# Softmax denominators as four 32-column tiles: a transformer layer on eight Trainium2 cores

## Chip, cores and metric

The kernel runs on the eight cores of one Trainium2 chip. Each core computes one sequence of 4096 tokens by itself; the cores exchange nothing. The metric is the device time of the slowest core, in microseconds (us).

## What is computed

One layer of a transformer with the normalization behind each part, for 8 sequences of 4096 tokens and 1024 features:

```
h = 16                                             # heads of 64
q, k, v = split_heads(x @ Wq + bq), split_heads(x @ Wk + bk), split_heads(x @ Wv + bv)
pattern = einsum('bhid,bhjd->bhij', k, q) / 8
prob = softmax(pattern, axis=-2)                   # over the keys
out = einsum('bhis,bhid->bhsd', prob, v)           # reference: query index s, key index i
x = layernorm(x + concat(out) @ Wo + bo)
x = layernorm(x + gelu(x @ w1 + b1) @ w2 + b2)     # 1024 -> 4096 -> 1024
```

Each query thus has a sum of exponentials over 4096 keys for each head (the denominator), by which its weighted sum of values is divided.

## The kernel before, in words

A recorder (`Tracer`) collects the instructions of each engine in program order with their semaphore waits, and writes them out at the end as five streams. PE, ACT, DVE, SP and POOL each work through their own stream in that order; on ACT and DVE every operation also waits for the one before it.

**Stage A** (the first 750 us or so) transposes x, casts the weights, and computes Q, K and V into DRAM. K is shifted by the mean key.

**Stage B** is the rest. It loops over eight chunks of 512 queries (`qc`), in each over eight pairs of heads (`p`), in each over 32 key tiles of 128 keys (`kc`). Four small functions record the work of one key tile, always for both heads of the pair:

- `scores(kc)` (line 796): two matmuls, one for each head, on 64 rows of the array each (row tiles), into `ps_s[kc % 2]`, 128 keys x 1024.
- `do_exp(kc)` (line 809): one ACT operation, exponential of 128 x 1024 from PSUM to `es_sb[kc % 2]`. It waits until the buffer's last reader is done (`es_free`) and for the scores.
- `pv(kc)` (line 819): two matmuls with 64 columns each (column tiles), values as weights, accumulated over the key tiles into `ps_o`: head 0 in partitions 0 to 63, head 1 in 64 to 127. At key tile 0 it waits for `norm_done`, the copy of `ps_o` of the pair before.
- `denom(kc)` (line 831): two matmuls of the same tiling with 64 columns of ones as weights, accumulated into `ps_d`; every partition of a head's half then holds the same denominators.

The order on PE is P·V of kc, denominators of kc, scores of kc + 2, and after every odd kc one *pump*: a step of the generator `make_post`, which records the output projection, LayerNorm, FFN and second LayerNorm of the query chunk before (lines 617 to 747). One step is for instance eight matmuls of 128 x 128 x 512 of the FFN (lines 665 and 709) with its eviction on DVE (line 676 or 721). `kc == 3` takes three steps in all, and the end of each pair one more:

```
for kc in range(NKC):
    pv(kc)
    vmm = denom(kc)
    es_free[kc % 2] = vmm
    if kc + 2 < NKC: scores(kc + 2)
    if kc + 1 < NKC: do_exp(kc + 1)
    if kc % 2 == 1: pump(1)
    if kc == 3: pump(2)
```

That makes 16 + 2 + 1 = 19 pumps in a pair. A chunk's `make_post` has 107 steps: 8 for the projection, 14 for a LayerNorm (twice), 32 for the first FFN product, 32 for the second, 4 for the output, and 3 that do nothing. GELU is one ACT operation for 16 hidden tiles (line 683), twice in a chunk. In the first chunk there is nothing to pump.

At the end of a pair DVE copies `ps_d` to `dD_sb` (line 860) and `ps_o` to `oO_sb` (line 861, `norm_done`), takes the reciprocal (line 862) and multiplies (lines 864 and 867) into `o_sb`, which the output projection reads one chunk later. POOL loads the next keys and values of a pair when the pair before has released them (lines 517 and 521), and Q at the end of a chunk (line 769). In the text a *seam* is the passage from one pair to the next.

Of the kernel before, what the change touches and what calls it, by code (L numbers as in the profile page):

```python
# [7 lines left out]
F32 = mybir.dt.float32  # L8
BF16 = mybir.dt.bfloat16
AF = mybir.ActivationFunctionType  # L10
ALU = mybir.AluOpType
# [3 lines left out]
E = 1024  # L15
# [4 lines left out]
NKC = 32  # L20
NEC = 8
NMC = 8
NHFC = 32
NST = 8
# [51 lines left out]
def build(debug=(), phases="AB", nqc=NQC, nst=NST, sparts="LTAV"):  # L76
# [15 lines left out]
    bv_d = nc.dram_tensor("bv", [1, E], F32, kind="ExternalInput").ap()  # L92
# [20 lines left out]
    with ExitStack() as st0:  # L113
        tr = Tracer(nc, st0)
        SB = lambda *a: st0.enter_context(nc.sbuf_tensor(*a))
        PS = lambda *a: st0.enter_context(nc.psum_tensor(*a))
        pe, act, dve = "PE", "ACT", "DVE"

        ones_b1 = SB("ones_b1", [1, 128], BF16)
        ones_f1 = SB("ones_f1", [1, 128], F32)  # L120
        ones32 = SB("ones32", [128, 32], BF16)
        ones_c1f = SB("ones_c1f", [128, 1], F32)
# [5 lines left out]
        b1_pp = SB("b1_pp", [128, NHFC], F32)  # L128
        kap_pp = SB("kap_pp", [128, NEC], F32)
        xmean = SB("xmean", [128, NEC], F32)  # L130
        xpart2 = SB("xpart2", [128, NEC * NST], F32)
        xmean_b = SB("xmean_b", [128, NEC], BF16)
        bv_row = SB("bv_row", [1, E], BF16)

        tr.op("dve", lambda e: e.memset(ones_b1[:], 1.0))
        tr.op("dve", lambda e: e.memset(ones_f1[:], 1.0))
        tr.op("dve", lambda e: e.memset(ones32[:], 1.0))
        v_ones = tr.op("dve", lambda e: e.memset(ones_c1f[:], 1.0), sem=dve)
        v_id = tr.op("sp", lambda e: e.dma_start(id_f[:], idm_d), sem="s_id", n=16)
        v_bv = tr.op("gp", lambda e: e.dma_start(bv_row[:], bv_d), sem="g_bv", n=16)  # L140

        with ExitStack() as stA:
            SBA = lambda *a: stA.enter_context(nc.sbuf_tensor(*a))
            PSA = lambda *a: stA.enter_context(nc.psum_tensor(*a))

            xt_bf = [SBA(f"xt_bf{i}", [128, S], BF16) for i in range(NEC)]
            wq_sb = SBA("wq_sb", [128, NEC * E], BF16)
# [16 lines left out]
            for bd, pp_t, nch in ((bq_d, bq_pp, NEC), (bk_d, bk_pp, NEC),  # L164
# [6 lines left out]
                for j4 in range(0, nch, 4):  # L171
                    nb = min(4, nch - j4)
                    v_tp = None
                    for jj in range(nb):
                        j = j4 + jj
                        fn = lambda e, j=j, jj=jj: e.transpose(
                            pst[0][:, jj * 128:(jj + 1) * 128],
                            brow[:, j * 128:(j + 1) * 128], id_f[:])
# [6 lines left out]
                        sem=dve)  # L185
# [4 lines left out]
            for w_src, w_dst in wcast_list:  # L190
# [3 lines left out]
                    sem="g_wc", n=16)  # L194
# [201 lines left out]
            for fc in range(NEC if alvl >= 5 else 0):  # L396
                v_mm = None
                for cc in range(NEC):
                    fn = lambda e, fc=fc, cc=cc: e.matmul(
                        pst[0][:, 0:1],  # L400
                        wk_sb[:, cc * E + fc * 128: cc * E + (fc + 1) * 128],
                        xmean_b[:, cc:cc + 1],
                        start=(cc == 0), stop=(cc == NEC - 1))
# [7 lines left out]
            for stp in range(NST if alvl >= 5 else 0):  # L411
# [3 lines left out]
                for fc in range(NEC):  # L415
# [3 lines left out]
                    for cc in range(NEC):  # L419
# [4 lines left out]
                            start=(cc == 0), stop=(cc == NEC - 1))  # L424
# [13 lines left out]
                    sem=f"s_qk{stp % 2}", n=16)  # L438
# [14 lines left out]
        wo_sb = [SB(f"wo_sb{i}", [128, E], BF16) for i in range(2)]  # L453
        w1_sb = [SB(f"w1_sb{i}", [128, E], BF16) for i in range(3)]
        w2_sb = [SB(f"w2_sb{i}", [128, HF // 2], BF16) for i in range(3)]
        es_sb = [SB(f"es_sb{i}", [128, 1024], BF16) for i in range(2)]
        o_sb = [SB(f"o_sb{i}", [128, S], BF16) for i in range(2)]
        hpre_sb = SB("hpre_sb", [128, 16 * 512], BF16)
        ones64 = SB("ones64", [128, 64], BF16)
        y1_sb = SB("y1_sb", [128, S], F32)  # L460
        h1b_sb = SB("h1b_sb", [128, S], BF16)
        h1f_sb = SB("h1f_sb", [128, S], F32)
# [42 lines left out]
        v_w2 = [0, 0, 0]  # L505
        es_free = {}
        norm_done = 0
        o_ready = {}
        last_pw = [0, 0]
        ln_app = 0  # L510
# [263 lines left out]
        for qc in qc_range:  # L774
            post_gen = make_post(qc - 1) if qc > 0 else None
            if qc == 0:
                tr.wait("pe", dve, v_ones64)
                load_q(0)
                load_kv(0)
                load_kv(1)  # L780
            for p in range(NP):
                b = p % 2
                if 1 <= p < NP - 1:
                    load_kv(p + 1)
                elif p == NP - 1 and qc + 1 in qc_range:
                    load_kv(0)
                sc_done = {}
                exp_done = {}

                def scores(kc, p=p, b=b):  # L790
                    if kc == 0:
                        tr.wait("pe", f"s_k{b}", v_k[b])
                        tr.wait("pe", "s_qb", v_q)
                    v = None
                    for hh in range(2):
                        fn = lambda e, p=p, b=b, kc=kc, hh=hh: e.matmul(  # L796
                            ps_s[kc % 2][:, hh * 512:(hh + 1) * 512],
                            k_sb[b][hh * 64:(hh + 1) * 64, kc * 128:(kc + 1) * 128],
                            q_sb[hh * 64:(hh + 1) * 64, p * 512:(p + 1) * 512],
                            start=True, stop=True, tile_position=(hh * 64, 0))  # L800
                        v = tr.op("pe", fn, sem=(pe if hh == 1 else None))
                    sc_done[kc] = v

                def do_exp(kc):
                    esb = kc % 2
                    tr.wait("act", pe, es_free.get(esb, 0))
                    tr.wait("act", pe, sc_done[kc])
                    exp_done[kc] = tr.op(
                        "act", lambda e, kc=kc, esb=esb: e.activation(  # L809
                            es_sb[esb][:], ps_s[kc % 2][:], AF.Exp, scale=SCALE))  # L810

                def pv(kc, p=p, b=b):
                    tr.wait("pe", act, exp_done[kc])
                    if kc == 0:
                        tr.wait("pe", f"s_v{b}", v_v[b])
                        tr.wait("pe", dve, norm_done)
                    esb = kc % 2
                    for hh in range(2):
                        tr.op("pe", lambda e, b=b, kc=kc, esb=esb, hh=hh: e.matmul(  # L819
                            ps_o[hh * 64:(hh + 1) * 64, :],  # L820
                            v_sb[b][:, kc * 128 + hh * 64: kc * 128 + (hh + 1) * 64],
                            es_sb[esb][:, hh * 512:(hh + 1) * 512],
                            start=(kc == 0), stop=(kc == NKC - 1),
                            skip_group_check=True,
                            tile_position=(0, hh * 64)))

                def denom(kc):
                    esb = kc % 2
                    v = None
                    for hh in range(2):  # L830
                        fn = lambda e, kc=kc, esb=esb, hh=hh: e.matmul(  # L831
                            ps_d[hh * 64:(hh + 1) * 64, :],
                            ones64[:],
                            es_sb[esb][:, hh * 512:(hh + 1) * 512],
                            start=(kc == 0), stop=(kc == NKC - 1),
                            skip_group_check=True,
                            tile_position=(0, hh * 64))
                        v = tr.op("pe", fn, sem=(pe if hh == 1 else None))
                    return v

                scores(0)
                do_exp(0)
                scores(1)
                vmm = 0
                for kc in range(NKC):
                    pv(kc)
                    vmm = denom(kc)
                    es_free[kc % 2] = vmm
                    if kc + 2 < NKC:
                        scores(kc + 2)  # L850
                    if kc + 1 < NKC:
                        do_exp(kc + 1)
                    if kc % 2 == 1:
                        pump(1)
                    if kc == 3:
                        pump(2)
                free_k[b] = vmm
                free_v[b] = vmm
                tr.wait("dve", pe, vmm)
                tr.op("dve", lambda e: e.tensor_copy(dD_sb[:], ps_d[:]))  # L860
                norm_done = tr.op("dve", lambda e: e.tensor_copy(oO_sb[:], ps_o[:]))  # L861
                tr.op("dve", lambda e: e.reciprocal(r_sb[:], dD_sb[:]))  # L862
                pcol = p * 512
                tr.op("dve", lambda e, pcol=pcol, qc=qc: e.tensor_tensor(
                    o_sb[qc % 2][0:64, pcol:pcol + 512],
                    oO_sb[0:64, :], r_sb[0:64, :], ALU.mult))
                o_last = tr.op("dve", lambda e, pcol=pcol, qc=qc: e.tensor_tensor(
                    o_sb[qc % 2][64:128, pcol:pcol + 512],
                    oO_sb[64:128, :], r_sb[64:128, :], ALU.mult))
                if p == NP - 1:  # L870
                    free_q = vmm
                pump(1)
            o_ready[qc] = o_last
            if qc + 1 in qc_range:
                load_kv(1)
                load_q(qc + 1)
            while post_gen is not None:
                pump(4)
# [56 lines left out]
```

How the kernel before makes its waits and increments, by code:

```python
    def wait(self, stream, sem, value):  # L49
        if value <= 0 or sem not in self.semh:
            return
        h = self.semh[sem]
        self.streams[stream].append(lambda e, h=h, v=value: e.wait_ge(h, v))
# [3 lines left out]
    def op(self, stream, fn, sem=None, n=1):  # L57
        ch = self.AUTO_CHAIN.get(stream)
        if ch is not None:
            self.wait(stream, ch, self.semv[ch])
            if sem is None:
                sem, n = ch, 1
            assert sem == ch
        if sem is None:
            self.streams[stream].append(fn)
            return None
        if sem not in self.semh:
            self._mk(sem)
        self.semv[sem] += n
        h = self.semh[sem]
        self.streams[stream].append(
            lambda e, fn=fn, h=h, n=n: fn(e).then_inc(h, n))
        return self.semv[sem]
```

## Time and profile before

| | |
|---|---|
| runs | 4670.48, 4673.96 and 4757.03 us; median 4673.96 |
| profiled execution, slowest core (3) | span 4677.1 us |
| spans of the eight cores | 4651.0 to 4677.1 us |
| mean granted clock of TensorE, core 3 | 0.906 |
| PE, ACT, DVE busy | 3609.9, 2269.7, 1538.1 us |

The profile has the device's work only: the span runs from the first to the last instruction of a core. Rows of the timeline begin with the start and the length in us; rows of one kind that follow each other are merged (x2, x8). Matmul ends are modelled, so two starts say more than a length. In brackets stands how long the engine had been idle, and who ended it.

### The profile page before, as it was taken

Reading aid. Unit: us, or ns where it says so; the run is one execution under the profiler, and the core shown is the slowest. Engines: PE = TensorE matmul, PEld = TensorE weight load, DVE = VectorE, ACT = ScalarE, POOL = GpSimd, SP = SyncE. Lnnn points to the kernel's source line nnn. Section 1 sums busy time; section 2 is a strip of 40 time slices with the busy share of each in tenths; the row PEclk is TensorE's granted clock in tenths of the full one; section 3 lists DMA queues with packets and bytes.
Section 4 is the critical chain, followed back from the end, with each engine's and each line's share of the span. In section 5 each row is a group of like instructions: output and inputs, shape, how many; then the busy total and the mean of one; then the engine's idle time right before and its main releaser. Section 6 shows DMA issues by size and latency. Waiting matters only on the chain.

```text
span 4677.1 us, 57655 instructions; the slowest of 8 cores (4651.0 to 4677.1 us)
## 1 busy us (share of the span) xinstructions
PE 3609.9 (77%) x19264; PEld 1206.8 (26%) x19264; DVE 1538.1 (33%) x2006; ACT 2269.7 (49%) x2127; POOL 193.6 (4%) x344
## 2 busy tenths in 40 slices
PE   5355697777987788778887888788878887888766
PEld 2122232221322222222222222222222222222222
DVE  2233442114223422343233323332424232424243
ACT  0000003885557655755566556665566556555610
POOL 0001100000000000000000000000000000000000
PEclk9677798998999899989998999999999999999977
DMA  8765513112431234123412342223232322332243
GB/s 161 179 160 136 151 59 104 55 55 84 97 95 72 89 82 111 59 84 95 111 64 84 89 108 73 84 82 91 85 96 77 90 85 89 90 84 82 57 88 77
DMA packets 746247, 433.76 MB, mean 93 GB/s; under 512 B 679269, under 2 KB 695781, under 8 KB 728553
## 3 DMA queue, kind: packets, MB, share of 16 engines
q1 hardware_dynamic: 706714, 237.12, 20.6%
q0 software_dynamic: 39248, 192.96, 13.9%
q8 instruction: 164, 2.69, 0.3%
q14 instruction: 121, 0.99, 0.1%
HBM read 377.59 MB, written 77.59 MB: 97 GB/s over the span
## 4 chain that ended last, share of the span: by engine, by line
PE 58%; ACT 14%; DVE 12%; DMA 9%; issue 6%; POOL 1%; DVEq 0%; ACTq 0%; SPq 0%; POOLq 0%
ACT es_sb L809 11%; PE ps_o L819 11%; PE ps_s L796 9%; PE ps_d L831 6%; PE ps_w L665 5%; PE ps_g L709 5%; PE ps_w L709 5%; PE ps_g L665 5%; PE psq L316 3%; PE psq L420 2%; ACT h_sb L683 2%; PE psv L343 2%; DMA wcast<-w 2%; DVE r_sb L862 2%; DVE sq_sb L592 2%
## 5 line engine op out<-in xcount | busy, mean ns | idle before, releaser
L809 ACT ACTIVATE es_sb<-ps_s 128x1024 bf16<-128x1024 f32 x2048 | 2097.4, 1024 | 1310.8 <-PE ps_s L796 1155.0
L819 PE MATMUL ps_o<-es_sb,v_sb 128*64 128x512 bf16 x4096 | 856.2, 408 | 380.5 <-ACT es_sb L809 322.0
L796 PE MATMUL ps_s<-q_sb,k_sb 64*128 64x512 bf16 x4096 | 816.5, 401 | 105.2 <-DMA q_sb<-q_scr 84.7
L831 PE MATMUL ps_d<-es_sb,ones 128*64 128x512 bf16 x4096 | 836.6, 391 | 0.0
L819 PEld LDWEIGHTS ps_o<-es_sb,v_sb 128*64 128x64 bf16 x4096 | 257.7, 107 | 1030.5 <-issue 1027.7
L796 PEld LDWEIGHTS ps_s<-q_sb,k_sb 64*128 64x128 bf16 x4096 | 192.9, 93 | 967.1 <-issue 967.1
L809 ACT ACT_TABLE_LOAD x15 | 19.2, 1283 | 799.0 <-PE ps_s L796 798.4
L860 DVE COPY dD_sb<-ps_d 128x512 f32<-128x512 f32 x64 | 44.3, 692 | 853.1 <-PE ps_d L831 850.9
L709 PE MATMUL ps_w<-h_sb,w_sb 128*128 128x512 bf16 x1024 | 261.1, 406 | 77.2 <-ACT h_sb L683 77.2
L665 PE MATMUL ps_w<-h1b_sb,w_sb 128*128 128x512 bf16 x1024 | 265.5, 406 | 59.5 <-DVE h1b_sb L599 51.7
L831 PEld LDWEIGHTS ps_d<-es_sb,ones 128*64 128x64 bf16 x4096 | 258.2, 111 | 2.9
L665 PE MATMUL ps_g<-h1b_sb,w_sb 128*128 128x512 bf16 x1024 | 244.9, 382 | 3.2 <-DMA w_sb<-w_scr 3.2
L709 PE MATMUL ps_g<-h_sb,w_sb 128*128 128x512 bf16 x1024 | 238.6, 380 | 0.0
L676 DVE TENSOR_SCALAR hpre_sb<-ps_w,b_pp 128x512 bf16<-128x512 f32 x128 | 96.1, 751 | 391.6 <-PE ps_w L665 313.2
L270 PE MATMUL pst<-id_f,xnat 128*128 128x128 f32 x256 | 60.8, 390 | 210.4 <-DVE xt_bf L281 172.7
L862 DVE RECIPROCAL r_sb<-dD_sb 128x512 f32<-128x512 f32 x64 | 214.6, 3353 | 6.9 <-DVE oO_sb L861 0.5
L676 DVE TENSOR_SCALAR hpre_sb<-ps_g,b_pp 128x512 bf16<-128x512 f32 x128 | 96.1, 751 | 290.1 <-PE ps_g L665 285.3
L517 POOL DMA_DIRECT2D k_sb<-k_scr x64 | 33.9, 529 | 3244.5 <-PE ps_d L831 1718.1
L316 PE MATMUL psq<-xt_bf,wq_sb 128*128 128x512 bf16 x512 | 129.9, 421 | 32.2 <-DVE xpart L289 32.2
L709 PEld LDWEIGHTS ps_w<-h_sb,w_sb 128*128 128x128 bf16 x1024 | 96.9, 102 | 215.6 <-issue 128.7
L665 PEld LDWEIGHTS ps_w<-h1b_sb,w_sb 128*128 128x128 bf16 x1024 | 95.7, 102 | 198.7 <-issue 115.6
L721 DVE SCALAR_TENSOR_TENSOR y_sb<-ps_w,b_pp,h1f_sb 128x512 f32<-128x512 f32 x32 | 24.0, 751 | 325.1 <-PE ps_w L709 324.4
(93 smaller groups left out, 2411.7 us busy)
## 6 DMA issues: line engine op xcount, KB each, us to landing
k_sb<-k_scr POOLq DMA_DIRECT2D x64, 1024.0 KB, 5.2
v_sb<-v_scr POOLq DMA_DIRECT2D x64, 1024.0 KB, 7.3
w_sb<-w_scr SPq DMA_DIRECT2D x256, 256.0 KB, 3.2
w_sb<-w_scr SPq DMA_DIRECT2D x128, 512.0 KB, 4.6
xnat<-x SPq DMA_DIRECT2D x8, 2048.0 KB, 10.6
xt_f<-xtf_b SPq DMA_DIRECT2D x64, 256.0 KB, 2.2
w_scr<-wcast SPq DMA_DIRECT2D x64, 256.0 KB, 3.7
wo_sb<-wo_scr SPq DMA_DIRECT2D x64, 256.0 KB, 3.8
```

The source lines that it names most:

```text
L316: fn = lambda e, fc=fc, cc=cc, stp=stp, qb=qb: e.matmul(psq[qb][:], wq_sb[:, cc * E + fc * 128: cc * E + (fc + 1) * 128], xt_bf[cc][:, stp ...
L343: tr.op("pe", lambda e, j=j, cc=cc, stp=stp, vb=vb, half=half: e.matmul(psv[vb][:, half * 512:(half + 1) * 512], xt_bf[cc][:, stp * 512 + ...
L420: fn = lambda e, fc=fc, cc=cc, stp=stp, qb=qb: e.matmul(psq[qb][:], wk_sb[:, cc * E + fc * 128: cc * E + (fc + 1) * 128], xt_bf[cc][:, stp ...
L592: tr.op("dve", lambda e, c=c: e.tensor_tensor(sq_sb[:], src_sb[:, c * 512:(c + 1) * 512], rb_sb[:], ALU.mult))
L665: fn = lambda e, cc=cc, wb=wb, pb=pb: e.matmul(pwb[pb][:], w1_sb[wb][:, cc * 128:(cc + 1) * 128], h1b_sb[:, cc * 512:(cc + 1) * 512], star ...
L676: last_pw[pb] = tr.op("dve", lambda e, hc=hc, pb=pb: e.tensor_scalar(hpre_sb[:, (hc % 16) * 512:(hc % 16 + 1) * 512], pwb[pb][:], b1_pp[:, ...
L709: fn = lambda e, hc=hc, wb=wb, pb=pb: e.matmul(pwb[pb][:], w2_sb[wb][:, (hc % 16) * 128:(hc % 16 + 1) * 128], h2_sb[:, hc * 512:(hc + 1) * ...
L796: fn = lambda e, p=p, b=b, kc=kc, hh=hh: e.matmul(ps_s[kc % 2][:, hh * 512:(hh + 1) * 512], k_sb[b][hh * 64:(hh + 1) * 64, kc * 128:(kc + ...
L809: "act", lambda e, kc=kc, esb=esb: e.activation(es_sb[esb][:], ps_s[kc % 2][:], AF.Exp, scale=SCALE))
L819: tr.op("pe", lambda e, b=b, kc=kc, esb=esb, hh=hh: e.matmul(ps_o[hh * 64:(hh + 1) * 64, :], v_sb[b][:, kc * 128 + hh * 64: kc * 128 + (hh ...
L831: fn = lambda e, kc=kc, esb=esb, hh=hh: e.matmul(ps_d[hh * 64:(hh + 1) * 64, :], ones64[:], es_sb[esb][:, hh * 512:(hh + 1) * 512], start= ...
L862: tr.op("dve", lambda e: e.reciprocal(r_sb[:], dD_sb[:]))
```

## The change

Denominators are no longer taken for every key tile, but after every odd one for two key tiles at once: four matmuls with 32 columns of ones, side by side in the array (head 0 even key tile, head 0 odd, head 1 even, head 1 odd), into four groups of 32 partitions of `ps_d`. At the end of a pair each group of 32 lacks the other half of its head's keys, and four additions on DVE bring them together: `dD_sb` (the copy) plus the neighbouring 32 partitions of `ps_d`. The first set of the next pair (kc 1) waits for the last of them (`dsum_done`). The exponentials get four buffers in place of two. To make room for them, three small tensors move into the memory of stage A, and one memset and one DMA of stage A are issued a little later.

```diff
-        ones_b1 = SB("ones_b1", [1, 128], BF16)
-        xpart2 = SB("xpart2", [128, NEC * NST], F32)
-        bv_row = SB("bv_row", [1, E], BF16)
...
+            ones_b1 = SBA("ones_b1", [1, 128], BF16)
+            xpart2 = SBA("xpart2", [128, NEC * NST], F32)
+            bv_row = SBA("bv_row", [1, E], BF16)
+            v_ones = tr.op("dve", lambda e: e.memset(ones_b1[:], 1.0), sem=dve)
+            v_bv = tr.op("gp", lambda e: e.dma_start(bv_row[:], bv_d), sem="g_bv", n=16)
...
-        es_sb = [SB(f"es_sb{i}", [128, 1024], BF16) for i in range(2)]
+        es_sb = [SB(f"es_sb{i}", [128, 1024], BF16) for i in range(4)]
-        ones64 = SB("ones64", [128, 64], BF16)
+        ones64 = SB("ones64", [128, 32], BF16)
...
                 def denom(kc):
-                    esb = kc % 2
                     v = None
+                    if kc == 1:
+                        tr.wait("pe", dve, dsum_done)
                     for hh in range(2):
-                        fn = lambda e, kc=kc, esb=esb, hh=hh: e.matmul(
-                            ps_d[hh * 64:(hh + 1) * 64, :],
-                            ones64[:],
-                            es_sb[esb][:, hh * 512:(hh + 1) * 512],
-                            start=(kc == 0), stop=(kc == NKC - 1),
-                            skip_group_check=True,
-                            tile_position=(0, hh * 64))
-                        v = tr.op("pe", fn, sem=(pe if hh == 1 else None))
+                        for par in range(2):
+                            j = hh * 2 + par
+                            esb = (kc - 1 + par) % 4
+                            fn = lambda e, kc=kc, esb=esb, hh=hh, j=j: e.matmul(
+                                ps_d[j * 32:(j + 1) * 32, :],
+                                ones64[:],
+                                es_sb[esb][:, hh * 512:(hh + 1) * 512],
+                                start=(kc == 1), stop=(kc == NKC - 1),
+                                skip_group_check=True,
+                                tile_position=(0, j * 32))
+                            v = tr.op("pe", fn, sem=(pe if j == 3 else None))
                     return v
...
                     pv(kc)
-                    vmm = denom(kc)
-                    es_free[kc % 2] = vmm
+                    if kc % 2 == 1:
+                        vmm = denom(kc)
+                        es_free[(kc - 1) % 4] = vmm
+                        es_free[kc % 4] = vmm
...
                 norm_done = tr.op("dve", lambda e: e.tensor_copy(oO_sb[:], ps_o[:]))
+                for j in range(4):
+                    dsum_done = tr.op("dve", lambda e, j=j: e.tensor_tensor(
+                        dD_sb[j * 32:(j + 1) * 32, :],
+                        ps_d[(j ^ 1) * 32:((j ^ 1) + 1) * 32, :],
+                        dD_sb[j * 32:(j + 1) * 32, :], ALU.add))
                 tr.op("dve", lambda e: e.reciprocal(r_sb[:], dD_sb[:]))
```

`do_exp` and `pv` index the buffers by `kc % 4` accordingly.

## Rows read from the trace of the kernel before

**Rows 1.** The page, part 1: busy us (share of the span) xinstructions of each engine.
```profile
PE 3609.9 (77%) x19264; PEld 1206.8 (26%) x19264; DVE 1538.1 (33%) x2006; ACT 2269.7 (49%) x2127; POOL 193.6 (4%) x344
```

**Rows 2.** The waits of the whole span: us in total, times, longest.
```profile
PE ps_o L819 <- ACT es_sb L809: 322.0, 975, 7.7
...
PE ps_o L819 <- DVE oO_sb L861: 48.9, 35, 1.9
```

**Rows 3.** The timeline of one step with a pump.
```profile
2301.18 0.38 PE L709 MATMUL ps_g<-h_sb,w_sb 128*128 128x512 bf16 x1
...
2301.49 0.41 PE L819 MATMUL ps_o<-es_sb,v_sb 128*64 128x512 bf16 x2
...
2301.73 0.38 PE L831 MATMUL ps_d<-es_sb,ones 128*64 128x512 bf16 x2
...
2302.04 0.39 PE L796 MATMUL ps_s<-q_sb,k_sb 64*128 64x512 bf16 x2
...
2302.36 0.41 PE L819 MATMUL ps_o<-es_sb,v_sb 128*64 128x512 bf16 x2
...
2302.59 2.14 ACT L809 ACTIVATE es_sb<-ps_s 128x1024 bf16<-128x1024 f32 x2 [1.44 <-PE ps_s L796]
2302.60 0.38 PE L831 MATMUL ps_d<-es_sb,ones 128*64 128x512 bf16 x2
...
2303.24 1.90 PE L709 MATMUL ps_g<-h_sb,w_sb 128*128 128x512 bf16 x8
...
2305.07 0.41 PE L819 MATMUL ps_o<-es_sb,v_sb 128*64 128x512 bf16 x2
```

**Rows 4.** The chain that ended last, 2455 to 2462 us: start, us, what.
```profile
2456.08 0.14 issue
2456.21 0.41 PE ps_o L819 x2
2456.62 0.22 PE ps_d L831 x2
2456.83 0.34 PE ps_s L796 x2
...
2457.31 1.03 ACT es_sb L809
```

**Rows 5.** Groups by line on DVE: busy us, mean ns of one, idle before.
```profile
L864 DVE TENSOR_TENSOR o_sb<-oO_sb,r_sb 64x512 bf16<-64x512 f32 x64 | 43.7, 683 | 7.0 <-DVE r_sb L862 0.5
...
L721 DVE SCALAR_TENSOR_TENSOR y_sb<-ps_g,b_pp,h1f_sb 128x512 f32<-128x512 f32 x32 | 24.0, 751 | 284.4 <-PE ps_g L709 284.4
```

**Rows 6.** The timeline of a quiet seam, without pumped work.
```profile
2469.76 0.69 DVE L860 COPY dD_sb<-ps_d 128x512 f32<-128x512 f32 x1 [31.40 <-PE ps_d L831]
2470.06 2.14 ACT L809 ACTIVATE es_sb<-ps_s 128x1024 bf16<-128x1024 f32 x2 [1.25 <-PE ps_s L796]
...
2470.55 0.69 DVE L861 COPY oO_sb<-ps_o 128x512 f32<-128x512 f32 x1
...
2471.47 0.41 PE L819 MATMUL ps_o<-es_sb,v_sb 128*64 128x512 bf16 x2 [1.36 <-DVE oO_sb L861]
...
2472.58 3.29 ACT L809 ACTIVATE es_sb<-ps_s 128x1024 bf16<-128x1024 f32 x3 [0.38 <-PE ps_s L796]
```

**Rows 7.** The timeline at two other seams, before pairs 1 and 2.
```profile
2120.60 3.57 PE L665 MATMUL ps_w<-h1b_sb,w_sb 128*128 128x512 bf16 x8 [4.81 <-DVE h1b_sb L599]
...
2169.69 3.35 DVE L862 RECIPROCAL r_sb<-dD_sb 128x512 f32<-128x512 f32 x1
...
2171.70 0.41 PE L831 MATMUL ps_d<-es_sb,ones 128*64 128x512 bf16 x2
```

**Rows 8.** POOL's loads behind two pairs, and a stretch (PEclk: granted clock).
```profile
1034.91 0.53 POOL L517 DMA_DIRECT2D k_sb<-k_scr  x1 [36.88 <-PE ps_s L796]
...
1073.90 0.53 POOL L517 DMA_DIRECT2D k_sb<-k_scr  x1 [37.94 <-PE ps_d L831]
...
1020.00:1040.00 20.00, 15.86 (x94) 4.13 (x94) 5.14 (x4) 15.98 (x16) 1.05 (x2) 0.92 0.18 67
```

More of the change, by code:

```diff
@@ L130, in build @@
         xmean = SB("xmean", [128, NEC], F32)
-        xpart2 = SB("xpart2", [128, NEC * NST], F32)
         xmean_b = SB("xmean_b", [128, NEC], BF16)
-        bv_row = SB("bv_row", [1, E], BF16)
-        tr.op("dve", lambda e: e.memset(ones_b1[:], 1.0))
         tr.op("dve", lambda e: e.memset(ones_f1[:], 1.0))
@@ L139, in build @@
         v_id = tr.op("sp", lambda e: e.dma_start(id_f[:], idm_d), sem="s_id", n=16)
-        v_bv = tr.op("gp", lambda e: e.dma_start(bv_row[:], bv_d), sem="g_bv", n=16)
         with ExitStack() as stA:
@@ L507, in build @@
         norm_done = 0
+        dsum_done = 0
         o_ready = {}
@@ L804, in do_exp @@
                 def do_exp(kc):
-                    esb = kc % 2
+                    esb = kc % 4
                     tr.wait("act", pe, es_free.get(esb, 0))
@@ L816, in pv @@
                         tr.wait("pe", dve, norm_done)
-                    esb = kc % 2
+                    esb = kc % 4
                     for hh in range(2):
@@ L827, in denom @@
                 def denom(kc):
-                    esb = kc % 2
                     v = None
+                    if kc == 1:
+                        tr.wait("pe", dve, dsum_done)
                     for hh in range(2):
-                        fn = lambda e, kc=kc, esb=esb, hh=hh: e.matmul(
-                            ps_d[hh * 64:(hh + 1) * 64, :],
-                            ones64[:],
-                            es_sb[esb][:, hh * 512:(hh + 1) * 512],
-                            start=(kc == 0), stop=(kc == NKC - 1),
-                            skip_group_check=True,
-                            tile_position=(0, hh * 64))
-                        v = tr.op("pe", fn, sem=(pe if hh == 1 else None))
+                        for par in range(2):
[9 more added lines that the diff above has]
+                            v = tr.op("pe", fn, sem=(pe if j == 3 else None))
                     return v
```

## The prediction

> **What bounds the kernel now.** I read the engine totals first, then the waits, then two stretches of the timeline, the chain of waits, and the seam between two head pairs. The totals [rows 1] name no bound: PE is busy for 77% of the span, ACT for 49%, DVE for 33%. The waits divide the attention loop in two. In 975 cases a P·V matmul waited for an exponential [rows 2], so there ACT and PE take turns; elsewhere PE never waits. Two stretches show why.
>
> *Steps with a pump* (two key tiles and eight matmuls of the FFN): PE runs without a gap and ACT idles 1.44 us of each step [rows 3]. The starts give the step: P·V to denominators 0.24, these to scores 0.31, scores to P·V 0.32, the second key tile 0.24 and, with its scores, 0.64 more, the eight matmuls 1.83 until the next P·V; together 3.58 us. PE is the bound.
>
> *Steps without a pump*: the chain goes from an exponential's end to the P·V 0.14 later, through denominators and scores, to the exponential after next [rows 4], 2456.08 to 2457.31 = 1.23 us. With the 1.03 us of the exponential that is about 2.27 us for two key tiles; ACT alone, two at 1.024 with 0.09 between (2.14 for a pair [rows 3]), would need 2.23. So the chain is the bound, ACT hardly slower, and the denominators are a link of it.
>
> How many there are: a query chunk takes 107 pumps, 64 of them FFN; a head pair gives 19 over 16 steps. Seven chunks: 448 x 16/19 = 377, less some 20 that wait for GELU: 355 steps of the first kind. The 975 waits are two to a step: 488, less first steps of pairs: 470 of the second.
>
> **The change, part by part.**
>
> *Tile changes.* Where the column split stays, the next pair of matmuls starts 0.21 to 0.24 us later. Where it changes, it takes 0.31 to 0.34: denominators to scores, scores to P·V, and also the last full-width matmul at 2301.18 to the P·V at 2301.49, where only the columns are split anew [rows 3]. So a change costs about 0.1 us. Today P·V to denominators has none. After the edit the odd key tile goes from two 64-column tiles to four 32-column tiles. No row shows that change; the nearest, full width to 64 columns, says 0.31, with the longer first P·V (0.41 against 0.38 [rows 3]) 0.34. Bounds: 0.21 (no change felt) and 0.34 plus another 0.21 (two tiles after two). I take 0.34.
> The Trainium skill (TensorEngine Tiling (Array Packing), Key Properties) says that changing the tiling mode, not just the tile, drains the engine; the row of the full-width matmul agrees for columns alone with 0.31 us, and no row shows 64 against 32. By that rule the step is the one I take.
>
> *The four matmuls side by side.* Pairs start within one hundredth of a microsecond in the timeline; four I cost at 0.01 more, so denominators to scores stay at 0.34.
> The Trainium skill (TensorE: Matmul & The Clock Gate, Measured speedup vs the span model) gives 2.38 times for three column tiles, that is 1.26 matmuls of time; an estimate from it is 0.06 us more for a set, which would make the sum about 50 us larger.
>
> *Pump steps.* P·V to scores 0.34, to P·V 0.32, to the four tiles 0.34, to scores 0.34, to the FFN 0.32, FFN 1.83: 3.49. Of the 0.22 or so that one set less should give, a new tile change takes half back. 355 x 0.09 = 32 us gained.
>
> *Steps without a pump.* Now the two key tiles differ. After the even one the chain loses its denominators, but the next exponential then waits for ACT itself. After the odd one the chain keeps its set, and P·V to denominators goes from 0.22 to 0.34. The two links follow each other in one step, so the longer one counts: 0.12 x 470 = 56 us lost. If the change of tiles is free, nothing is lost and at most 0.04 a step gained.
>
> *Four adds on DVE.* Bounds for one: 0.68 (a multiply on 64 partitions, no PSUM [rows 5]) and 0.75 (two inputs, one in PSUM [rows 5]); fewer partitions make none shorter. I take 0.75 as the nearest, with 0.10 between operations (dD copy to oO copy [rows 6]): 3.4 us on 64 pairs, ahead of the reciprocal. PE does not wait for the reciprocal, but the new wait stands before the first set of the next pair, and PE takes its queue in order: scores of key tile 3, and all behind them, wait too.
> A quiet seam [rows 6]: oO copy done at 2471.24, adds done 2474.64, plus 0.23 as from copy to P·V: first set at 2474.87. Without the wait it would start at 2472.20 (second exponential's end) + 0.14 + 0.34 = 2472.68. Its scores, 0.34 later, lead to an exponential after another 0.55 (scores to ACT in [rows 3]), at 2475.76, against 2473.70 now: about 2.05 us, which nothing wins back, as the chain sets the pace.
> P·V waited at a seam for the oO copy 35 times [rows 2]: seven seams of the first chunk and four of each other. Of these, 21 are quiet: 43 us. The seam before pair 1 stands ahead of LayerNorm operations for which PE waits anyway (4.81 us [rows 7]), and that before pair 5 likewise before the output: there all 3.4 us count, 14 times: 48. Before pair 2 the reciprocal starts at 2169.69 and the second set at 2171.70 [rows 7]; the adds end near 2173.0, and the FFN evictions behind them come later too: I take 2.5, seven times: 18. Before pairs 3 and 4 two blocks of FFN matmuls or GELU cover the adds, before pair 0 the load of Q; without that cover they would cost 2 us each. After the last pair DVE is waited for directly: 3. Together 112 us (100 with adds of 0.68).
>
> *Clock.* In one seam of the first chunk the granted clock fell (0.92 in that window) and the pair took 1.06 us more: the load behind it idled 37.94 us against 36.88 [rows 8]. PE had idled shortly before. A second idle time per seam makes this likelier: half of 21 times 1.06: 11 us (bounds 0 and 22).
>
> *Buffers and the rest.* Four es buffers only loosen a wait that was not last (scores release the exponential). Moving the small tensors touches no queue in the loop; one DMA and one memset stand a little later in a start that waits for far longer loads: nothing, and some microseconds if not hidden.
>
> *Sum.* -32 + 56 + 112 + 11 = +147 on the profiled 4677.1 us (the slowest core, little lies around it): 4824. The median of the runs is 3.1 lower: 4821, say 4820.
>
> **The rivals.**
> *64 to 32 columns without a change cost* (not slower, by the 2% that a measurement of this kernel can tell from no change). Place: P·V to denominators of the odd key tile. Pump steps become 3.39 (0.19 x 355 = 67 gained), the chain loses nothing; the adds (112) and some clock (5) stay: +50, 4724. For it: within equal column splits weights are loaded under the running matmul. Against: 128 to 64 costs 0.1. Each 0.1 us of this step is worth 0.1 x (355 + 470) = 82 us, so it decides while the step costs less than some 0.05 us over today's 0.21 to 0.24.
> *Four tiles run two after two*, so that the edit doesn't do what it says: 0.21 more in each step, (355 + 470) x 0.21 = 173: +320, 4994. Against: pairs run fully side by side.
> *The clock at half in the pumpless steps*, as PE has a sixth less to do there: a step at half clock would take some 0.7 us longer (three PE links of 0.3 doubled, less the idle time); in a third of 470 steps, +110: 4930. Against: it holds while PE waits in each step today.
> *Faster by over 2%* needs 93 us; the largest steady gain is 67 to 85, and for the adds to vanish too nothing in the profile speaks.
>
> **How the numbers follow.** Forecast 0.58 (own range 4765 to 4890), free change 0.20, two after two 0.09, clock 0.07, unseen 0.06. Slower by over 2% (above 4767): 0.54 + 0.09 + 0.07 + 0.02 = 0.72; within 2%: 0.04 + 0.20 = 0.24; faster: 0.04. The range 4700 to 4945 takes in the free change and the clock case and leaves out most of two after two.
>
> **What would show it.** P·V to the four tiles at 0.31 to 0.34 in the timeline; pump steps of 3.45 to 3.50; pumpless steps of 2.35 to 2.40 with exponentials in unequal pairs; at each quiet seam a wait of PE on DVE's adds of about 2 us before ps_d, some 35 to 42 in the list of waits; four adds of 0.7 to 0.75 us per pair. I am wrong if pump steps fall under 3.42, pumpless steps stay at 2.27, or the new wait is not in the list.

## The result, and the profile after

The changed kernel takes 5075.86 us (median of four runs, 5072.44 to 5080.05); the kernel before, run beside it, takes 4672.22 (median of all four; 4670.48 without the one at 4757.03). The ratio is 1.0867, interval 1.0851 to 1.0883: 404 us slower, where the prediction said 4820 and at most 4945. Runs in which one die was disturbed are left out everywhere below; of e1, e2, e5 and e10 one run each is left, so these have no interval.

The page of the changed kernel: the span, the engine totals that answer to [rows 1], and the granted clock in 40 equal slices (tenths of full speed).

```profile
span 5078.5 us, 58228 instructions; the slowest of 8 cores (4942.6 to 5078.5 us)
...
PE 4026.5 (79%) x19264; PEld 1277.4 (25%) x19264; DVE 1713.9 (34%) x2262; ACT 2268.1 (45%) x2127; POOL 193.6 (4%) x344
...
PEclk9677795556995689668976797689757976797587
```

The same strip on the page of before:

```profile
PEclk9677798998999899989998999999999999999977
```

PE has a sixth less attention work (five sets of matmuls side by side for two key tiles, where it had six; a set is what one call of `scores`, `pv` or `denom` puts into the array), yet its busy time rose from 3609.9 to 4026.5 us. The strip says why: once attention begins (the seventh slice), before stays at 8 and 9 up to the last two slices, after falls to 5 and 6 again and again. A matmul at half clock counts as busy for longer. The spans of two cores of the changed kernel, with their mean granted clock:

```profile
core 1: 5078.5 us, clock 0.755
...
core 6: 4942.6 us, clock 0.812
```

Eight cores ran the same instructions and lie 136 us apart, the lower clock on the longer span; before they lay within 26. There are two levels, 1.0 (2.4 GHz) and 0.5 (1.2 GHz), so the time at half is (1 - clock)/0.5 of the span: 2488 us on core 1, where core 3 of before (0.906) spent 879.

Now the timeline of core 1, three stretches: a step without a pump, a seam, a step with a pump (this answers to [rows 3]).

```profile
940.50 0.64 PE L821 MATMUL ps_o<-es_sb,v_sb 128*64 128x512 bf16 x2 [0.21 <-ACT es_sb L811]
941.07 0.62 PE L837 MATMUL ps_d<-es_sb,ones 128*32 128x512 bf16 x4
941.61 0.61 PE L798 MATMUL ps_s<-q_sb,k_sb 64*128 64x512 bf16 x2
942.38 2.14 ACT L811 ACTIVATE es_sb<-ps_s 128x1024 bf16<-128x1024 f32 x2 [0.91 <-PE ps_s L798]
943.55 0.64 PE L821 MATMUL ps_o<-es_sb,v_sb 128*64 128x512 bf16 x2 [0.21 <-ACT es_sb L811]
...
964.79 3.06 DVE L871 TENSOR_TENSOR dD_sb<-ps_d,dD_sb 32x512 f32<-32x512 f32 x4
965.08 0.64 PE L821 MATMUL ps_o<-es_sb,v_sb 128*64 128x512 bf16 x2 [1.11 <-ACT es_sb L811]
966.19 0.64 PE L821 MATMUL ps_o<-es_sb,v_sb 128*64 128x512 bf16 x2
968.00 0.59 PE L837 MATMUL ps_d<-es_sb,ones 128*32 128x512 bf16 x1 [1.17 <-DVE dD_sb L871]
...
1291.86 1.90 PE L667 MATMUL ps_w<-h1b_sb,w_sb 128*128 128x512 bf16 x8
1293.69 0.41 PE L821 MATMUL ps_o<-es_sb,v_sb 128*64 128x512 bf16 x2
1294.03 0.39 PE L798 MATMUL ps_s<-q_sb,k_sb 64*128 64x512 bf16 x2
1294.35 0.41 PE L821 MATMUL ps_o<-es_sb,v_sb 128*64 128x512 bf16 x2
1294.68 0.40 PE L837 MATMUL ps_d<-es_sb,ones 128*32 128x512 bf16 x4
1295.02 0.39 PE L798 MATMUL ps_s<-q_sb,k_sb 64*128 64x512 bf16 x2
1295.34 1.04 PE L667 MATMUL ps_g<-h1b_sb,w_sb 128*128 128x512 bf16 x4
```

A pumpless step on core 6:

```profile
955.50 0.41 PE L821 MATMUL ps_o<-es_sb,v_sb 128*64 128x512 bf16 x2 [0.54 <-ACT es_sb L811]
955.84 0.40 PE L837 MATMUL ps_d<-es_sb,ones 128*32 128x512 bf16 x4
956.17 0.39 PE L798 MATMUL ps_s<-q_sb,k_sb 64*128 64x512 bf16 x2
956.72 2.14 ACT L811 ACTIVATE es_sb<-ps_s 128x1024 bf16<-128x1024 f32 x2 [0.24 <-PE ps_s L798]
957.88 0.41 PE L821 MATMUL ps_o<-es_sb,v_sb 128*64 128x512 bf16 x2 [0.54 <-ACT es_sb L811]
```

The step with a pump, from one block of FFN matmuls to the next (1291.86 to 1295.34), takes 3.48 us; 3.49 was predicted. The pumpless step on core 6, P·V to P·V, takes 2.38; 2.39 was predicted. But on core 1 the same step takes 3.05 (940.50 to 943.55): each PE link, from the start of one set to the start of the next, is 0.54 to 0.57 instead of 0.33, and the wait of P·V for the exponential is shorter (0.21 against 0.54), so PE looks busier.

The waits of the whole span (us, times, longest; the first line answers to [rows 2]), and the group of the adds on DVE (busy us, mean ns of one):

```profile
PE ps_o L821 <- ACT es_sb L811: 296.6, 582, 8.2
...
PE ps_d L837 <- DVE dD_sb L871: 51.1, 42, 1.8
```
```profile
L871 DVE TENSOR_TENSOR dD_sb<-ps_d,dD_sb 32x512 f32<-32x512 f32 x256 | 175.9, 687 | 27.4 <-DVE dD_sb L871 0.9
```

P·V now waits for an exponential about once in a pumpless step where it waited twice (975 times): after the even key tile ACT sets the pace, as forecast. The new wait is there, 42 times, and with 51 us in all it is not by itself what costs 404. The windows (busy us and count of PE, PEld, DVE, ACT, POOL, then granted clock, DMA share, GB/s) of core 1:

```profile
780.00:800.00 20.00, 18.50 (x82) 4.02 (x80) 0.00 (x0) 13.65 (x14) 0.00 (x0) 0.50 0.00 1
...
960.00:980.00 20.00, 16.11 (x68) 3.39 (x66) 8.85 (x9) 11.69 (x12) 1.05 (x2) 0.50 0.27 105
1020.00:1040.00 20.00, 18.56 (x78) 3.89 (x76) 3.99 (x3) 13.30 (x13) 0.00 (x0) 0.50 0.08 34
1280.00:1300.00 20.00, 20.00 (x118) 7.06 (x117) 4.50 (x6) 12.08 (x12) 0.00 (x0) 1.00 0.35 79
```

Two windows of before (core 3), the second with a seam:

```profile
780.00:800.00 20.00, 16.48 (x108) 4.62 (x104) 0.00 (x0) 17.82 (x18) 0.00 (x0) 1.00 0.01 1
...
880.00:900.00 20.00, 15.14 (x100) 4.15 (x96) 6.11 (x5) 16.59 (x17) 1.06 (x2) 1.00 0.27 106
```

The window of 1020 to 1040 is the one that [rows 8] shows of before, with the clock at 0.92 there and at 0.50 here. The clock stays at 0.50 long after the seam, and it is 1.00 where FFN matmuls are pumped. On core 1 no seam threw it down in this chunk: both kernels enter attention with the clock down (0.54 on core 1 in 740 to 760; 0.66 on core 3 of before in 760 to 780), before is back at 1.00 in 780 to 800, and core 1 stays at 0.50 in every window from 760 to 1180, although its first adds come only after 800. So the question for the runs was what keeps the clock down between the seams.

### The profile page after: what moved, and what is told of

Its sections match the earlier page's. It is cut to its first block, busy times and chain, and to the rows that moved or that the text cites. A ratio compares the mean times of both kernels' runs of the same rounds, so it can differ in the third digit from the quotient of the medians.

```text
span 5078.5 us, 58228 instructions; the slowest of 8 cores (4942.6 to 5078.5 us)
## 1 busy us (share of the span) xinstructions
PE 4026.5 (79%) x19264; PEld 1277.4 (25%) x19264; DVE 1713.9 (34%) x2262; ACT 2268.1 (45%) x2127; POOL 193.6 (4%) x344
## 4 chain that ended last, share of the span: by engine, by line
PE 59%; DVE 13%; ACT 13%; DMA 7%; issue 6%; POOL 1%; DVEq 0%; ACTq 0%; SPq 0%; POOLq 0%
PE ps_o L821 11%; ACT es_sb L811 10%; PE ps_s L798 10%; PE ps_d L837 8%; PE ps_w L711 5%; PE ps_g L711 5%; PE ps_w L667 5%; PE ps_g L667 4%; PE psq L317 3%; DVE dD_sb L871 2%; PE psq L421 2%; ACT h_sb L685 2%; PE psv L344 2%; DMA wcast<-w 2%; DMA y<-out_sb 1%
## 5 line engine op out<-in xcount | busy, mean ns | idle before, releaser
L821 PE MATMUL ps_o<-es_sb,v_sb 128*64 128x512 bf16 x4096 | 1062.3, 513 | 324.9 <-ACT es_sb L811 296.6
L798 PE MATMUL ps_s<-q_sb,k_sb 64*128 64x512 bf16 x4096 | 1011.8, 496 | 109.6 <-DMA q_sb<-q_scr 89.1
L837 PE MATMUL ps_d<-es_sb,ones 128*32 128x512 bf16 x4096 | 521.3, 499 | 51.1 <-DVE dD_sb L871 51.1
L837 PEld LDWEIGHTS ps_d<-es_sb,ones 128*32 128x32 bf16 x4096 | 109.4, 96 | 400.6 <-issue 400.6
L871 DVE TENSOR_TENSOR dD_sb<-ps_d,dD_sb 32x512 f32<-32x512 f32 x256 | 175.9, 687 | 27.4 <-DVE dD_sb L871 0.9
```

The source lines that it names most:

```text
L798: fn = lambda e, p=p, b=b, kc=kc, hh=hh: e.matmul(ps_s[kc % 2][:, hh * 512:(hh + 1) * 512], k_sb[b][hh * 64:(hh + 1) * 64, kc * 128:(kc + ...
L821: tr.op("pe", lambda e, b=b, kc=kc, esb=esb, hh=hh: e.matmul(ps_o[hh * 64:(hh + 1) * 64, :], v_sb[b][:, kc * 128 + hh * 64: kc * 128 + (hh ...
L837: fn = lambda e, kc=kc, esb=esb, hh=hh, j=j: e.matmul(ps_d[j * 32:(j + 1) * 32, :], ones64[:], es_sb[esb][:, hh * 512:(hh + 1) * 512], sta ...
L871: dsum_done = tr.op("dve", lambda e, j=j: e.tensor_tensor(dD_sb[j * 32:(j + 1) * 32, :], ps_d[(j ^ 1) * 32:((j ^ 1) + 1) * 32, :], dD_sb[j ...
```

## The experiments

Four theories went into them. T1: a pumpless step has five sets of matmuls where it had six, and with so little work a clock that has once fallen does not come back. T2: the wait for the adds at each seam throws the clock down. T3: sets of 32 columns count for less than sets of 64. T4: the 32-column tiles, or the change to them, hold it down.

### e1_no_adds: the changed kernel without the adds

```diff
-                for j in range(4):
-                    dsum_done = tr.op("dve", lambda e, j=j: e.tensor_tensor(
...
+                dsum_done = norm_done
```

> The changed kernel without the four adds and without the wait for them (the other half of each denominator is left out of the output). Theory 1, activity: with five sets of matmuls where there were six, PE has too little to do in the pumpless steps for the clock to come back once it has fallen; then the clock stays low here too, mean under 0.85 and 4900 to 5030 us. Theory 2, the seam: the second idle time of PE at each seam throws the clock down; without it the clock is at 0.88 or more and the time is 4672 - 32 + 56 = about 4700 us.

Measured: 4910.74 us, cores at 0.790 to 0.839. No PE matmul waits for an add any more, and only 165 of the 404 us are gone. The windows of core 7 and, behind them, of core 4:

```profile
880.00:900.00 20.00, 15.80 (x84) 3.96 (x82) 6.11 (x5) 14.00 (x15) 1.06 (x2) 0.71 0.28 106
...
960.00:980.00 20.00, 18.49 (x82) 4.06 (x80) 0.00 (x0) 13.55 (x14) 0.00 (x0) 0.50 0.01 1
```
```profile
880.00:900.00 20.00, 14.82 (x100) 4.80 (x100) 5.32 (x4) 17.23 (x18) 0.53 (x1) 1.00 0.28 106
...
960.00:980.00 20.00, 15.18 (x106) 4.87 (x104) 3.92 (x3) 17.20 (x18) 0.00 (x0) 1.00 0.25 102
```

One program, one chip, the same stretch. Core 7 loses the clock at the seam in 880 to 900 and does not get it back up to 1040; core 4 passes the same seam at 1.00 and keeps 1.00. On these two cores the loop of five sets holds the level it has; elsewhere it does come back (core 5 is at 0.50 in 820 to 860 and at 0.92 in 860 to 900). The adds are thus not needed for a low clock that lasts (against T2 alone); what they add is seen in e9 and e10.

### e2_old_plus_wait: the kernel before with the wait

Four adds of the same cost into a tile that is overwritten afterwards, and the same wait at kc 1; the denominators stay as before.

```diff
+                    if kc == 1:
+                        tr.wait("pe", dve, dsum_done)
...
+                for j in range(4):
+                    dsum_done = tr.op("dve", lambda e, j=j: e.tensor_tensor(
+                        r_sb[j * 32:(j + 1) * 32, :],
+                        oO_sb[j * 32:(j + 1) * 32, :],
+                        dD_sb[j * 32:(j + 1) * 32, :], ALU.add))
                 tr.op("dve", lambda e: e.reciprocal(r_sb[:], dD_sb[:]))
```

> The kernel before, with four adds on DVE (their result is thrown away) and PE's wait for the last of them ahead of the denominators of key tile 1: the seam of the changed kernel, the matmuls of the old one. Theory 1: the clock falls at seams and comes back within a step or two; mean 0.88 or more, 4672 + 112 + about 20 = 4780 to 4820 us. Theory 2: the clock falls at each seam and stays down as in the changed kernel, mean under 0.82, 4950 us or more.

Measured: 4808.97 us, 139 over before (4670.11), clock 0.881 to 0.886. Windows of core 7:

```profile
860.00:880.00 20.00, 16.39 (x106) 4.54 (x104) 0.40 (x1) 16.98 (x18) 0.03 (x1) 1.00 0.00 1
880.00:900.00 20.00, 14.89 (x82) 3.80 (x82) 8.44 (x9) 14.64 (x15) 1.02 (x2) 0.83 0.28 106
900.00:920.00 20.00, 16.36 (x106) 4.52 (x102) 0.00 (x0) 18.04 (x18) 0.00 (x0) 1.00 0.00 1
```

With six sets the wait throws the clock down too (0.83 in the window with the seam), but in the next window it is 1.00 (before, without the wait, passes 880 to 900 at 1.00). So the wait and the short fall cost 139 us, and the rest of the 404 is not theirs alone.

### e3_four_each: the kernel before with four 32-column tiles for every key tile

```diff
-                    for hh in range(2):
...
+                    for j in range(4):
+                        hh = j // 2
...
-                            tile_position=(0, hh * 64))
+                            tile_position=(0, j * 32))
```

> The kernel before, with the denominators of every key tile as four 32-column tiles (each head's sum twice), no adds, no wait: as many sets as before, with the tile change after every P.V. Theory 1: the clock is that of the kernel before (0.88 or more) and two tile changes a step cost 0.2 x 355 + 0.24 x 470 = 184 us: about 4856 us, pumpless steps of 2.51 and pump steps of 3.78 us. Theory 3, that sets of 32-column tiles count less for the clock: mean under 0.85 and over 5000 us.

Measured: 4827.32 us, ratio 1.0336 (1.0306 to 1.0366), clock 0.904 to 0.909. The clock is that of before, so 32-column sets as such are not what lowers it: T3 falls. Pump steps take 3.81 us (3.58 + 2 x 0.12), so the change of tile costs 0.12 in each set. Pumpless steps take 2.38 where I expected 2.51: I had counted the dearer link for both key tiles, but the chains of even and odd key tiles run side by side, and the step grows by one link only.

### e4_scores_twice: a sixth set given back where nothing is pumped

The scores of even key tiles are issued twice, with the same result, where there is no `post_gen`.

```diff
                     if kc + 2 < NKC:
+                        if kc % 2 == 0 and post_gen is None:
+                            scores(kc + 2)
                         scores(kc + 2)
```

> The changed kernel, with the scores after an even key tile issued twice (same result) wherever nothing is pumped: six sets again in each pumpless step, the second one in time that the chain leaves over. Theory 1: the clock comes back, mean 0.87 or more, and the time falls to what was forecast without a clock loss, 4810 to 4850 us, pumpless steps of 2.38 us. Theory 2: the wait at the seam stays, so the clock stays near 0.77 and the time above 5000 us.

Measured: 4903.32 and 4893.19 us, ratio 1.0489 (1.0459 to 1.0520), clock 0.841 to 0.847. More work on PE made the kernel 178 us faster than the changed one. Where the scores were doubled the clock comes back: on core 2 the steps after a seam, from P·V of an odd key tile to the next, read 4.85, 3.19, 2.51 and 2.38 (from 890.28 us on), full clock after two steps. I had expected 4810 to 4850; the rest lies in pairs 0, 1 and 5 of the later chunks, where the pumps hold LayerNorm steps with little for PE. There steps still took 3.05.

### e5_odd_only64: five sets, old tiles, no adds

Two 64-column tiles after odd key tiles only; the denominators of even key tiles are left out.

```diff
-                        for par in range(2):
-                            j = hh * 2 + par
-                            esb = (kc - 1 + par) % 4
...
-                            tile_position=(0, j * 32))
+                            tile_position=(0, hh * 64))
```

> The changed kernel with the old two 64-column tiles, after odd key tiles only, for that key tile alone (the even tiles' denominators are left out of the output), no adds, no wait for them: five sets a step as in the changed kernel, but no 32-column tiles and no new tile change. Theory 1, activity alone: the clock stays low once it has fallen, mean 0.85 or less as in the run without adds, and of the 78 us that pump steps of 3.36 us give nothing is left: 4760 to 4830 us. Theory 4, that the 32-column tiles or the tile change hold the clock down: mean 0.88 or more, pumpless steps of 2.27 us, about 4600 us.

Measured: 4663.71 us, clock 0.870 to 0.875: between what T1 and T4 expected. Pump steps take 3.37 us (0.11 less than with the 32-column tiles), pumpless steps 2.27 at full clock, as before. Windows of core 4, the first with a seam:

```profile
940.00:960.00 20.00, 14.66 (x80) 3.90 (x80) 5.33 (x4) 16.28 (x16) 1.05 (x2) 0.89 0.14 51
...
980.00:1000.00 20.00, 13.96 (x84) 4.26 (x84) 6.11 (x5) 17.07 (x17) 1.05 (x2) 1.00 0.25 93
```

The clock falls at some seams (to half for one to five steps) and mostly returns, later than with six sets and sooner than with the 32-column tiles. Five sets alone thus make the return slower, but the clock does return; only with the new tiles, or the dearer links they bring (half-clock step 2.93 here, 3.05 there), does it stay down for whole pairs. In time, by the sums of the expectations: this run is some 64 us over the 4600 that was expected with the clock up, e1 some 211 over its 4700. What in the tiles makes the difference stays open.

### e6_no_adds_scores_twice: e1 and e4 in one

> The changed kernel without adds and their wait (half of each denominator is left out of the output) and with the scores of even key tiles issued twice where nothing is pumped: both suspects gone at once. Theory 1 (five sets cannot bring the clock back, the wait throws it down): only the steady terms are left, 4672 - 32 + 56 + about 20 = 4700 to 4730 us, mean clock 0.87 or more. If a third cause holds the clock down, over 4780 us.

Measured: 4791.71 and 4774.26 us, ratio 1.0215 (1.0028 to 1.0402), clock 0.855 to 0.867. A miss, 44 and 62 us above what was expected, and by itself no case against a third cause (over 4780 was expected then; one run is above, one below). The trace has, as in e4, steps of 3.05 in pairs 0, 1 and 5. The next pair of runs tests whether they are the reason.

### e9_no_adds_thin and e10_adds_thin: the doubled scores wherever PE has little to do

```diff
                     if kc + 2 < NKC:
+                        thin = (qc == 0 or p >= 5 or (p == 0 and kc >= 14)
+                                or (p == 1 and kc < 10) or (p == 4 and kc >= 24))
+                        if kc % 2 == 0 and thin:
+                            scores(kc + 2)
                         scores(kc + 2)
```

e9 does this to e1 (half of each denominator is left out), e10 to the changed kernel as it is.

> As the run without adds and with doubled scores, but the scores of even key tiles are doubled also in the LayerNorm and output stretches of head pairs 0, 1, 4 and 5, which had stayed at the low clock there (steps of 3.05 us). Theory 1 (five sets cannot bring the clock back): these some 13 steps a chunk come back to 2.38 us, 0.67 x 13 x 7 = 60 us off the 4774 to 4790 us of that run: 4705 to 4735 us, mean clock 0.88 or more. If a third cause holds the clock down there: no change, 4770 to 4790 us.

> Full work: the changed kernel with adds and their wait, scores of even key tiles doubled in all thin stretches. What it takes more than the run above is the price of the seam alone: 112 us of waiting (forecast) and about 1.2 us of low clock at some 28 seams, 35 us: 4850 to 4880 us, mean clock 0.85 to 0.87. If the clock falls for longer behind the wait: over 4900 us.

Measured: e9 4705.91 us (median of three), ratio 1.0065 (1.0042 to 1.0088), clock 0.892 to 0.897; e10 4834.78 us, clock 0.875 to 0.880, with 42 waits for the adds. e9 came out as theory 1 expected; e10 is 15 us under the range expected for it. A window of e9, core 5:

```profile
960.00:980.00 20.00, 15.77 (x102) 4.20 (x100) 5.64 (x5) 15.10 (x15) 1.05 (x2) 0.87 0.21 82
```

Two windows of e10, core 4:

```profile
880.00:900.00 20.00, 14.96 (x93) 3.85 (x94) 8.86 (x9) 13.22 (x14) 1.06 (x2) 0.83 0.26 105
900.00:920.00 20.00, 16.68 (x118) 4.89 (x118) 0.00 (x0) 17.21 (x18) 0.00 (x0) 1.00 0.00 1
```

From the timeline of the same core, the set that waits for the adds at the seam in the first window, and from its waits, those of the whole span:

```profile
890.11 0.62 PE L837 MATMUL ps_d<-es_sb,ones 128*32 128x512 bf16 x4 [1.82 <-DVE dD_sb L875]
...
PE ps_d L837 <- DVE dD_sb L875: 56.1, 42, 1.8
```

e10 has the clock of e2: down in the window of the seam, back in the next. It does all of the changed kernel's work and, in the steps where PE has little to do, one set more, and is 241 us faster. With that the 404 us fall into three parts: e9 over before +30 (the ratio times 4672), e10 over e9 +129, the changed kernel over e10 +241; together 400.

### e7_mix and e8_late_only: the four tiles only where PE is the bound

e7 takes the four tiles only where FFN matmuls are pumped (pairs 2 and 3 of all chunks but the first); elsewhere the old denominators, and in the first chunk and pairs 5 to 7 the scores go ahead of them. e8 has the second part alone. Both compute everything.

```diff
+                four = qc > 0 and p in (2, 3)
+                late = qc == 0 or p >= 5
...
+                    if late and kc + 2 < NKC:
+                        scores(kc + 2)
+                    if not four:
+                        vmm = denom2(kc)
...
+                    elif kc % 2 == 1:
+                        vmm = denom4(kc)
...
-                    if kc + 2 < NKC:
+                    if not late and kc + 2 < NKC:
```

> Full work. Four-tile denominators in head pairs 2 and 3 of each chunk with pumped work only, where PE is the bound and the seam behind hides the adds (about 26 pump steps a chunk, 0.1 us each, seven chunks: 18 us); the old denominators elsewhere, and in the pairs without pumped FFN work (first chunk, pairs 5 to 7) ahead of them the scores of the tile after next, which takes the denominators out of the chain so that ACT bounds at 2.23 us in place of 2.27 (400 steps of 0.04: 16 us). Theory 1: clock as before (0.90), 4672 - 34 = about 4638 us, 4620 to 4660. If the four tiles lower the clock by themselves: over 4690 us.

> Full work. The run before without its four-tile pairs: old denominators everywhere, the scores ahead of them in the pairs without pumped FFN work, four exponential buffers. Expected 4672 - 16 = about 4656 us (4640 to 4670), pumpless steps of 2.23 us, clock 0.90. If PE's order does not matter there: 4672.

Measured: e7 4630.95, 4632.12, 4635.48 and 4626.12 us, ratio 0.9891 (0.9824 to 0.9958), clock 0.903 to 0.907; e8 4650.17 to 4655.54 us in six runs and 4707.24 in a seventh, ratio 0.9977 (0.9919 to 1.0034). So e7 gains 1.1% over the kernel before, less than the 2% that the prediction counts as clear, and for e8 by itself no gain is shown. A pumpless step of e7 on core 7:

```profile
900.02 0.41 PE L821 MATMUL ps_o<-es_sb,v_sb 128*64 128x512 bf16 x2
900.36 0.39 PE L798 MATMUL ps_s<-q_sb,k_sb 64*128 64x512 bf16 x2
900.68 0.41 PE L856 MATMUL ps_d<-es_sb,ones 128*64 128x512 bf16 x2
...
902.25 0.41 PE L821 MATMUL ps_o<-es_sb,v_sb 128*64 128x512 bf16 x2
```

With the denominators out of the chain the step is 2.23 us, what ACT alone needs. And e7 is 23 us under e8 (4631.5 against 4654.5, the medians, the seventh run of e8 left out; with it 4654.7): seven chunks of two pairs with 16 pump steps each are 224 steps at 0.10 (3.58 to 3.48), or 22. The four tiles do pay, where PE is the bound and the clock is held by other work.

## Why the prediction was wrong

The direction held, and the steps of the loop came out within a few us; the one that failed, the clock, is worth more than all others.

- *Tile changes*: right. P·V to the four tiles is 0.33 (1294.35 to 1294.68) at full clock, 0.34 taken. The rival of a free change would have had pump steps of 3.39; they are 3.48.
- *Four matmuls side by side*: right. From the four tiles to the scores it is 0.34, as taken; the rival of two after two wanted 0.21 more. The Trainium skill (TensorE: Matmul & The Clock Gate, Measured speedup vs the span model) led to an estimate of 0.06 more for a set; the trace does not show it (0.34 on core 1, 0.33 on core 6).
- *Pump steps* (-32) *and steps without a pump* (+56): right, 3.48 and 2.38 for 3.49 and 2.39. e9, where the clock is mostly up and nothing is added, stands at +30 (interval 20 to 41) against +24.
- *Adds and the wait at the seam* (+112, and 11 for the clock at the seam): near as a sum, +129 in e10 over e9 and +139 in e2 over before. The adds were too dear: 0.69 us each and 3.06 for the four, where 3.4 was put. By the sum the first set at a quiet seam waits 2.19 (2472.68 to 2474.87); with 3.06 that is 1.85, and at a quiet seam of e10 it reads 1.82. But the listed waits are shorter on the mean (51.1 / 42 = 1.2 on core 1, where the P·V ahead of them comes late, at half clock) and make only 56 of the 129 us of e10. Of the rest a part is the clock, which falls at the seam for about two steps, and a part may be DVE's later work; no run separates them, so that the sum came out near is in part luck.
- *Clock* (+11): this step failed. It said that the clock falls for one step at half of 21 seams, taken over from a kernel in which it came back by itself. With five sets and the new tiles it often does not: core 1 is at half clock in most pumpless steps, 0.67 us dearer each (3.05 - 2.38; the rival had put 0.7), and even where no seam threw it down. Sized from the rows: core 1 spends 2488 us at half clock, core 4 of e10 (0.878, span 4833.2) 1179; the 1309 us between, at 0.67 lost in 3.05, make 288, and the spans differ by 245. Not all of that time lies in pumpless steps, so this is an estimate of the right size and no more.
- *The rival with the clock at half* had the mechanism, a part of its reason (a sixth less to do; e5 shows that this alone is not enough) and nearly the price of a step, and got 0.07 and "a third of 470 steps". What spoke against it, "it holds while PE waits in each step today", was read from a loop with six sets and says nothing of one with five. The waits were seen to be the same; the work between them was not weighed.

The Trainium skill (TensorE: Matmul & The Clock Gate, What's actually happening) says that the gate sets the clock by how busy PE has been, and raises it after a stretch of sustained work. The windows agree that work is what counts (e10 against the changed kernel), but "busy" as a profile counts it is not a guide: PE is busy 18.56 of 20 us on core 1 at 0.50, and 16.68 on core 4 of e10 at 1.00. At half clock the same work simply lasts longer.

What is shown: the wait at the seam throws the clock down (e2; e10 over e9); in the changed kernel it then often stays down, or does not come up when attention begins (core 1), and one set more, with all else in the program the same, brings it back (e4, e10); 32-column tiles alone, with six sets, do not keep it down (e3), nor do five sets alone with the old tiles (e5). Without the wait it thus takes both, fewer sets and the new tiles (e1 against e5); five sets with the old tiles and the wait were not run. What stays open is what in the tiles does it when there are five sets, the tiles themselves or the longer step they make, and why cores with the same instructions come back at different times.

## What to carry to other kernels

Where PE takes turns with another engine, work removed from PE gained nothing in the step itself here (2.27 us before and in e5, 2.38 after) and cost the clock: compare what PE has to do in a step, not its busy share, with the loop whose clock is known to hold, and give a falling clock a price in all such steps, not at its trigger alone, beginning with the first step of the loop. An edit that pays where PE is the bound (0.10 us a step here) belongs there only; the same edit everywhere was 404 us slower, and in two pairs of eight it was part of a version 1.1% faster (interval 0.4 to 1.8%). Mean clock and span of every core are the first view to read after such an edit: cores that ran the same instructions and differ by 136 us can't be explained by instructions.

## What was not expected of the hardware

- A loop can run at either level of the clock: in e1, from 900 to 1040 us, core 4 stayed at 1.00 and core 7 at 0.50, PE busy 15.18 and 18.49 of 20 us.
- Repeating matmuls whose result was there already made the kernel faster, by 178 us (e4) and 241 us (e10).
- The change between 64 and 32 columns costs as much as that between full width and 64 (0.10 to 0.12 us a set), while four 32-column tiles take hardly longer than two of 64: 0.33 to 0.34 us to the scores, against 0.31 in [rows 3].
- An add on 32 partitions takes 687 ns, the multiply on 64 partitions 683 [rows 5]: fewer partitions save nothing.
